# All four stages of the last query block in two halves, and side work in other turns

**Trace summary.** How to read it: one execution, slowest core, us unless ns; L and a number is a source line. 1 busy time by engine, 2 the same in 40 slices (tenths; PEclk the granted TensorE clock), 3 DMA queues, 4 the chain that set the end, 5 groups by cost and what they waited for, 6 DMA issues and landing times.

```text
span 875.7 us, 14154 instructions
## 1 busy us (share of the span) xinstructions
PE 745.8 (85%) x5340; PEld 480.0 (55%) x5340; DVE 598.3 (68%) x1062; ACT 508.8 (58%) x677; POOL 414.6 (47%) x483
## 2 busy tenths in 40 slices
PE   2776888778887788877799989889989999999995
PEld 1443343323332332323278767677778788788885
DVE  5789799899989999987257555638654664562213
ACT  2465688588886788897854456344434434443322
POOL 5032462433130504060935764547466665756663
PEclk9999799799998999999999999999999999999998
DMA  4001002100010000001000100221020011002000
GB/s 107 1 1 26 1 1 74 49 1 1 2 49 25 2 1 1 2 11 39 1 2 24 49 25 1 94 75 49 24 98 1 25 50 49 24 1 97 25 1 24
DMA packets 20162, 24.80 MB, mean 28 GB/s; under 512 B 3168, under 2 KB 18528, under 8 KB 19072
## 3 DMA queue, kind: packets, MB, share of 16 engines
q1 hardware_dynamic: 20096, 23.91, 8.7%
HBM read 20.17 MB, written 2.16 MB: 26 GB/s over the span
## 4 chain that ended last, share of the span: by engine, by line
PE 48%; DVE 31%; ACT 8%; issue 8%; POOL 4%; DMA 1%; SPq 0%; ACTq 0%; POOLq 0%; DVEq 0%
DVE pmax L854 18%; PE pair L1618 5%; PE pair L1619 5%; PE pair L1620 5%; ACT pexp L948 4%; PE pair L1078 4%; PE pair L1060 3%; PE pair L1583 3%; PE pair L1579 2%; PE pair L1580 2%; PE pair L1612 2%; PE pair L1613 2%; PE tail L1099 2%; PE tail L1651 2%; DVE bn6f L1451 1%
## 5 line engine op out<-in xcount | busy, mean ns | idle before, releaser
L854 DVE TENSOR_REDUCE pmax<-pair 128x2 f32<-128x1024 f32 (+2 forms) x290 | 304.1, 1097 | 36.6 <-PE pair L1060 23.3
L948 ACT ACTIVATE pexp<-pair 128x1024 bf16<-128x1024 f32 x273 | 272.5, 1021 | 59.1 <-PE pair L1078 26.4
L1426 DVE TENSOR_TENSOR act<-act,pair 128x512 f32<-128x512 f32 x96 | 65.7, 684 | 172.1 <-ACT act L1335 171.9
L1266 POOL TENSOR_TENSOR hid<-act,hid 128x512 fp32r<-128x512 f32 x96 | 127.1, 1325 | 83.1 <-ACT hid L1307 83.1
L1078 PE MATMUL pair<-qmt,kz 64*128 64x512 bf16 (+3 forms) x640 | 117.4, 368 | 31.4 <-DVE pmax L854 25.1
L1060 PE MATMUL pair<-kz,qt 64*128 64x512 bf16 (+3 forms) x640 | 119.2, 377 | 22.1 <-ACT pexp L948 11.9
L1307 ACT ACTIVATE hid<-act 128x512 fp32r<-128x512 f32 x96 | 60.5, 631 | 131.9 <-POOL act L1295 109.4
L686 POOL CAST qtok<-negm 128x16 bf16<-128x16 f32 (+1 forms) x17 | 4.2, 249 | 236.8 <-DVE negm L867 219.1
L1295 POOL TENSOR_TENSOR act<-act,wb 128x512 f32<-128x512 f32 x62 | 83.7, 1350 | 45.4 <-DVE act L1426 45.3
L1335 ACT ACTIVATE act<-pair 128x512 f32<-128x512 f32 x96 | 56.9, 593 | 57.9 <-PE pair L1620 35.8
L1078 PEld LDWEIGHTS pair<-qmt,kz 64*128 64x128 bf16 x640 | 35.4, 94 | 96.7 <-issue 87.4
(11 more groups left out here) (222 smaller groups left out, 1459.8 us busy)
## 6 DMA issues: line engine op xcount, KB each, us to landing
wb<-router_rows SPq DMA_DIRECT2D x8, 1024.0 KB, 4.7
stage<-in_wg SPq DMA_DIRECT2D x8, 256.0 KB, 2.7
stage<-in_wu SPq DMA_DIRECT2D x8, 256.0 KB, 3.0
stage<-in_wd SPq DMA_DIRECT2D x8, 256.0 KB, 5.2
kz<-kstack SPq DMA_DIRECT2D x12, 128.0 KB, 2.5
out_x<-x SPq DMA_DIRECT2D x3, 512.0 KB, 3.1
x<-in_x SPq DMA_DIRECT2D x4, 256.0 KB, 3.6
stage<-in_w1t SPq DMA_DIRECT2D x2, 512.0 KB, 5.4
```

Of the source, the lines that this page charges most:

```text
L854: ins = nc.vector.tensor_reduce(pmax[s % 2][:, R * t + pr:R * t + pr + 3:2, c], ps[:, :, at:at + w], AX.X, ALU.max)
L948: nc.scalar.activation(pexp[n % PEXP][:, :, 0:w], pair[score_no[it] % 3][:, :, 0:w], ACT.Exp, scale=DH ** -0.5).then_inc(S["exp_done"], 1)
L1266: g.tensor_tensor(hid[n % 3][1][:], act_s[n % 3][:], hid[n % 3][0][:].bitcast(F32), ALU.subtract).then_inc(S["lo_done"], 1)
```

**Timings so far.**

| | before |
|---|---|
| time, median of three runs | 876.5 us |
| time of the profiled execution | 877.47 us |
| its span | 875.7 us |
| busy PE, DVE, ACT, POOL | 745.8, 598.3, 508.8, 414.6 us |
| mean granted clock of TensorE | 0.963 of full speed |
| 375 to 400 us: busy PE, DVE, ACT | 20.33, 21.45, 22.70 us |
| 400 to 425 us: busy PE, DVE, ACT; clock | 17.71, 16.31, 16.31 us; 0.86 |
| 550 to 575 us: busy PE; clock | 18.35 us; 0.93 |
| 575 to 600 us: busy PE; clock | 24.64 us; 0.93 |

**Computes.**

```python
q = q * cos + rotate_half(q) * sin
k = k * cos + rotate_half(k) * sin
attn = jnp.where(causal, jnp.einsum('bikgd,bjkd->bkgij', qg, k) * D ** -0.5, lowest)
p = softmax(attn)
x = x + _layernorm(einsum('bkgij,bjkd->bikgd', p, v).reshape(b, t, H * D) @ Wo)
...
h = _layernorm(x)
x = x + _layernorm(fwht(silu(h @ W1.T) * (h @ W3.T)) @ W2.T)
...
x = x + _layernorm(_layernorm(x) @ (Wr + Wc) + bias)      # decay matrices, 256 x 256
...
h = _layernorm(x)
weights = _golden_weights(h, Wr, temperature)             # T x 8, top two if no expert is in the zone
e_out = einsum('betf,efd->betd', silu(h @ Wg) * (h @ Wu), Wd)
x = x + _layernorm(einsum('bte,betd->btd', weights, e_out))
```

**Modification.** Stages 12 to 15 are all cut into two halves of two heads, where only stage 15 was. The list of max tiles runs ahead of the exp tiles by one half there, not by one stage, and at an even rate; the last max tile stands after turn 10 of the 30 in stage 15, where it stood after turn 4. All `qmT` copies are ScalarE's, where those of the last two stages were VectorE's. The side work of attention stands at other turns. In the second list the greedy loop is replaced by a table, `HALVES`, that gives the half unit of each item, and the reciprocal root of a norm on GpSimd (`rs`) has a place of its own behind its statistics (`ls`).

```diff
--- before.py
+++ after.py
@@ -68,8 +69,8 @@
 ROPE_AFTER = 2
 KEYS = 7
 TURNS = 2
-LAST_PAIRS = 40
 LEAD = 4
+HALVED = 12
 NU0 = NB * C0
 UB = E * FC
 NU = NU0 + NB * UB
...
@@ -132,27 +133,27 @@
     return groups
 
 
-QKV_AT = {0: (1, 1, (2, 3, 4, 5)), 3: (2, 0, (1, 2, 4, 4)), 7: (3, 4, (5, 6, 7, 8))}
+QKV_AT = {0: (1, 1, (2, 3, 4, 5)), 4: (2, 1, (5, 7, 8, 9)), 7: (3, 6, (7, 8, 9, 10))}
 BESIDE = {
     0: [(1 + t + ROPE_AFTER, ("rope", 1, t)) for t in range(TB)],
     1: [(1, ("ln_stats", ("in", 2))), (2, ("ln_apply", ("in", 2))), (3, ("ln_tile", 2, 0)), (4, ("ln_tile", 2, 1))],
     2: [(2, ("ln_tile", 2, 2)), (3, ("ln_tile", 2, 3)), (3, ("ln_stats", ("in", 3)))],
-    3: [(4, ("ln_apply", ("in", 3))), (4, ("rope", 2, 0))],
-    4: [(1, ("rope", 2, 1)), (4, ("zero", 2)), (9, ("rope", 2, 2))],
-    5: [(1, ("rope", 2, 3)), (9, ("ln_tile", 3, 0)), (11, ("ln_tile", 3, 1))],
-    6: [(1, ("ln_tile", 3, 2)), (3, ("ln_tile", 3, 3)), (9, ("prep13", 0))],
-    7: [(1, ("prep13", 1)), (9, ("rope", 3, 0))],
-    8: [(1, ("zero", 3)), (3, ("rope", 3, 1)), (9, ("rope", 3, 2))],
-    9: [(2, ("rope", 3, 3)), (9, ("prep13", 2))],
+    3: [(4, ("ln_apply", ("in", 3)))],
+    4: [(4, ("zero", 2)), (9, ("rope", 2, 0)), (11, ("rope", 2, 1))],
+    5: [(1, ("rope", 2, 2)), (9, ("rope", 2, 3))],
+    6: [(1, ("ln_tile", 3, 0)), (2, ("ln_tile", 3, 1)), (9, ("ln_tile", 3, 2)), (10, ("ln_tile", 3, 3))],
+    7: [(1, ("prep13", 0)), (11, ("zero", 3))],
+    8: [(1, ("rope", 3, 0)), (4, ("rope", 3, 1)), (8, ("rope", 3, 2)), (17, ("rope", 3, 3))],
+    9: [(2, ("prep13", 1)), (9, ("prep13", 2))],
     10: [(2, ("prep13", 3)), (17, ("hadamard", 0))],
     11: [(10, ("w2T", 0, 0)), (12, ("w2lo", 0, 0)), (13, ("w2T", 0, 1)), (15, ("w2lo", 0, 1))],
     12: [(1, ("hadamard", 1)), (14, ("decay", 0))],
     13: [(1, ("decay", 1)), (5, ("w2T", 1, 0)), (7, ("w2lo", 1, 0)), (9, ("w2T", 1, 1)), (11, ("w2lo", 1, 1)),
          (14, ("decay", 2))],
     14: [(1, ("ln_stats", ("post", 0))), (3, ("ln_apply", ("post", 0))), (3, ("x1", 0)), (16, ("decay", 3))],
-    15: [(7, ("ln_stats", ("ffn", 0))), (8, ("ln_stats", ("post", 1))), (9, ("ln_apply", ("ffn", 0))),
-         (10, ("ln_apply", ("post", 1))), (10, ("x1", 1)), (11, ("x1T", 0)), (12, ("ln_stats", ("post", 2))),
-         (14, ("ln_apply", ("post", 2))), (14, ("x1", 2))],
+    15: [(12, ("ln_stats", ("ffn", 0))), (14, ("ln_apply", ("ffn", 0))), (13, ("ln_stats", ("post", 1))),
+         (15, ("ln_apply", ("post", 1))), (15, ("x1", 1)), (16, ("ln_stats", ("post", 2))),
+         (18, ("ln_apply", ("post", 2))), (18, ("x1", 2)), (18, ("x1T", 0))],
 }
 
 
@@ -168,7 +169,8 @@
     plan += [("rope", 0, t) for t in range(TB)]
     plan += [("ln_stats", ("in", 1)), ("kT", 0, 0), ("qT", 0)]
     maxima = [(s, i) for s in range(NS) for i in range(len(max_tiles(s)))]
-    begin = [maxima.index((s, 0)) for s in range(NS)] + [len(maxima)] * 2
+    units = [(s, h) for s in range(NS) for h in range(R // heads_at_once(s))]
+    begin = [maxima.index((s, h * len(max_tiles(s)) * heads_at_once(s) // R)) for s, h in units] + [len(maxima)] * 2
     issued = 0
 
     def issue_maxima(upto):
@@ -191,6 +193,7 @@
     for s in range(NS):
         qb, g = divmod(s, G)
         n = len(exp_tiles(s))
+        size = n * heads_at_once(s) // R
         groups = pv_groups(s)
         side = {}
 
@@ -200,13 +203,13 @@
 
         if s:
             at(3, ("oT", s - 1))
-            at(4, ("norm", s - 1))
+            at(3, ("norm", s - 1))
         if s + 2 < NS:
             at(max(n // 2 - 1, 1), ("qT", s + 2))
-        if g == 0 and s:
-            at(6, ("aT", qb - 1))
-            at(7, ("y", qb - 1, 0))
-            at(9, ("y", qb - 1, 1))
+        if s in (G + 1, 2 * G, 3 * G):
+            at(6, ("aT", s // G - 1))
+            at(7, ("y", s // G - 1, 0))
+            at(9, ("y", s // G - 1, 1))
         if g == 2 and qb + 1 < NB:
             at(KEYS if qb else 0, ("kT", qb + 1, 0))
             at(KEYS + 2 if qb else 1, ("kT", qb + 1, 1))
@@ -219,16 +222,14 @@
             at(i, it)
         for i in range(n):
             plan += side.get(i, [])
-            if i == 0:
+            u, iu = units.index((s, i // size)), i % size
+            if iu == 0:
                 while later:
                     plan.append(later.pop(0)[1])
             plan.append(("exp", s, i))
             for item in later:
                 item[0] -= 1
-            if s < NS - 2:
-                issue_maxima(begin[s + 1] + LEAD + (i + 1) * (begin[s + 2] - begin[s + 1]) // n)
-            else:
-                issue_maxima(begin[NS - 1] + LEAD + (i + 1 + n * (s - NS + 2)) * len(max_tiles(NS - 1)) // LAST_PAIRS)
+            issue_maxima(begin[u + 1] + LEAD + (iu + 1) * (begin[u + 2] - begin[u + 1]) // size)
             while later and later[0][0] <= 0:
                 plan.append(later.pop(0)[1])
             ended = [j for j, group in enumerate(groups) if group[-1] == i]
@@ -246,109 +247,71 @@
               ("ln_stats", ("post", NB - 1)), ("ln_apply", ("post", NB - 1)), ("x1", NB - 1)]
 
 
+HALVES = {
+    "last": (0, 2, 2, 5, 9, 11, 14, 20),
+    ("split_gu", 0): (14,),
+    ("split_gu", 1): (28,),
+    ("split_gu", 2): (32,),
+    ("split_gu", 3): (50,),
+    ("split_gu", 4): (52,),
+    ("split_gu", 5): (55,),
+    ("split_gu", 6): (78,),
+    ("split_gu", 7): (82,),
+    ("split_dn", 0): (61,),
+    ("split_dn", 1): (73,),
+    ("split_dn", 2): (80,),
+    ("split_dn", 3): (88,),
+    ("input", 1): (2, 3, 11),
+    ("input", 2): (15, 17, 28),
+    ("input", 3): (33, 37, 45),
+    ("ffn", 0): (18, 20, 21, 22, 23, 24),
+    ("ffn", 1): (35, 36, 38, 39, 41, 43),
+    ("ffn", 2): (51, 52, 52, 57, 58, 62),
+    ("ffn", 3): (67, 70, 72, 73, 74, 74),
+    ("mix", 0): (24, 27, 29, 32, 36, 36, 39, 39, 41),
+    ("mix", 1): (58, 58, 63, 65, 66, 66, 67, 70, 70),
+    ("mix", 2): (90, 91, 92, 95, 96, 97, 98, 101, 101),
+    ("mix", 3): (123, 124, 125, 128, 131, 131, 133, 134, 134),
+    ("route", 0): (42, 42, 45, 48, 50, 51, 52, 53, 55, 57, 58, 62, 64, 65),
+    ("route", 1): (74, 74, 76, 81, 83, 83, 83, 83, 84, 85, 86, 90, 90, 91),
+    ("route", 2): (103, 103, 108, 111, 113, 114, 115, 115, 117, 118, 119, 123, 123, 128),
+    ("route", 3): (136, 137, 141, 144, 146, 147, 148, 149, 150, 151, 152, 156, 156, 163),
+    ("out", 0): (98, 101, 101, 103, 105, 106),
+    ("out", 1): (131, 135, 135, 137, 138, 139),
+    ("out", 2): (161, 164, 167, 170, 178, 178),
+    ("out", 3): (195, 195, 195, 195),
+}
+
+
 def ffn_plan():
 
 
-
-
-
...
+    def norm(what, b):
+        return [[("ls", (what, b))], [("rs", (what, b))], [("lf", (what, b))]]
+
+    chain = {"last": [[it] for it in LAST_BLOCK] + [[("gate",)]]}
+    for j in range(E):
+        chain["split_gu", j] = [[("split_gu", j)]]
+    for j in range(E // 2):
+        chain["split_dn", j] = [[("split_dn", j)]]
+    for b in range(1, NB):
+        chain["input", b] = [[("ln_stats", ("ffn", b))], [("ln_apply", ("ffn", b))], [("x1T", b)]]
+    for b in range(NB):
+        chain["ffn", b] = [[("evac", b)], [("yT", b)]] + norm("f", b) + [[("add", ("f", b))]]
+        chain["mix", b] = norm("m", b) + [[("x2T", b)], [("mix", b)]] + norm("d", b) + [[("add", ("d", b))]]
+        chain["route", b] = (norm("e", b) + [[("x3T", b)], [("route", b)], [("routeT", b)], [("route_exp", b)]] +
+                             [[("weigh", b, k)] for k in range(4)] + [[("wT", b)], [("rows", b, 0)], [("rows", b, 1)]])
+        chain["out", b] = ([[("evac2", b)], [("yT2", b)]] if b < NB - 1 else []) + norm("z", b) + [
+            [("add", ("z", b)), ("store", b)]]
+    at = collections.defaultdict(list)
+    for name, groups in chain.items():
+        for items, half in zip(groups, HALVES[name]):
+            at[half] += items
     plan = []
...
     for n in range(NU + 2):
...
+        plan += ([("gu", n)] if n < NU else []) + at.pop(2 * n, [])
+        plan += ([("down", n - 2)] if n >= 2 else []) + at.pop(2 * n + 1, [])
+    assert not at
     return plan
 
 
@@ -373,6 +336,10 @@
     end_no = index_of(plan1, ("max_end",))
     last_max = [("max", s, len(max_tiles(s)) - 1) for s in range(NS)]
     last_exp = [("exp", s, len(exp_tiles(s)) - 1) for s in range(NS)]
+    exp_unit = lambda s, i: end_no[("max_end", s, i * (R // heads_at_once(s)) // len(exp_tiles(s)))]
+    unit_exps = [0] * len(end_no)
+    for _, s, i in exp_no:
+        unit_exps[exp_unit(s, i)] = exp_no[("exp", s, i)] + 1
     lnb = index_of(plan1 + plan2, ("ln_stats",))
     lnf = index_of(plan2, ("ls",))
     rs_no = {it: i for i, it in enumerate(x for x in plan1 if x[0] == "ln_apply" and (
@@ -401,7 +368,7 @@
         EARLY = [("xT", 0)] + [("qkv", 0, t) for t in range(TB)] + [("kT", 0, 0), ("qT", 0), ("kT", 0, 1)]
         in_sums = lambda it: it in EARLY and EARLY.index(it) % 2 == 1
         BY_POOL = (("rope", 0, 0),)
-        COPIES_BY_DVE = [x for x in plan1 if x[0] == "qmT" and x[1] >= NS - 2] + [("o_evac", NS - 2), ("x1T", 0)]
```

(25 more changed lines are left out.)

**Estimate beforehand.** Attention was taken as bound by exp and max tiles together, the FFNs by TensorE. Attention gives 6.1 + 2.7 - 3 - 2 = 3.8 us, the FFNs 8 us: 876.5 - 3.8 - 8 = 864.7 us, range 854 to 876 us.

**Outcome.** The kernel now needs 3.5% less time.

The kernel after takes 845.88 us (median of four runs, 844.99 to 846.39), the kernel before 876.86 us beside it: a ratio of 0.9647, with a 95% interval of 0.9628 to 0.9666. That is 31 us faster, outside the range of 854 to 876 us, and 2.6 times the forecast gain of 11.8 us. The profiled execution took 846.39 us, its span is 844.6 us.

What follows compares the result with a forecast made beforehand.

Steps and rivals of the forecast that it cites:

- Half of TensorE's 15.8 us of waits in the FFNs go, and 8 us is all they give: In the FFNs, bound by TensorE: half of its named waits counted as removed, the rest as moved, a gain of 8 us.
- the four waits that were named: TensorE's FFN waits: 7.5 us hidden tile's low part, 4.1 us split of X, 2.8 us normalised tile, 1.4 us router's weights.
- GpSimd's roots and the weight splits: In the FFN side work: the table gives both places of their own, within the 8 us of removed TensorE waits.
- The shorter tail: Behind attention's last max tile: 19 exp tiles instead of 25, 6.1 us, and TensorE's wait for normalised rows gone, 2.7 us.
- the 2.7 us wait for the normalised rows: In attention's tail: TensorE's wait for the first FFN's rows should go, as their transposes stand several turns behind the norm.
- the six exp tiles: In attention's tail: six exp tiles of 1.02 us move under the max tiles, taking 6.1 us off.
- What the halves cost: In attention: 3 us for three more stages in halves and 2 us for VectorE idling in stage 11.
- the extra tiles: Three more halved stages each bring one more exp tile, max tile, join and copy: 1 us a stage, 3 us.
- the idle time in stage 11: In stage 11, with 15 max tiles beside 21 exp tiles, VectorE idles a little: 2 us.
- The prediction's case for a slower kernel: Hand-over from maxima to exp tiles exposed at eight halves, 1.5 us each; TensorE's expert waits only moved: 882 us; slower 0.13.

**Why the prediction was wrong.**

The direction was right and the size was not: 11.8 us were forecast and 31 us came. The main cause of the outcome is the new table for the FFN side work. With the old FFN list in its place and all else new the kernel took 864.0 us, against 845.9 us: 18 of the 31 us. The side turns of attention's earlier stages give 7 us more. Stages 11 to 15, with the halves and the new turns of the last stage, gave 8 us; the halves alone made the kernel 8 us slower. By the traces before and after, three terms make up the 19 us that the forecast lacks: the FFNs (8 us forecast, 16.1 us found), the side turns ahead of stage 11 (nothing, 7 us) and stages 11 to 15 (3.8 us, 8.0 us).

- **Half of TensorE's 15.8 us of waits in the FFNs go, and 8 us is all they give: near for the waits, wrong for the price.** The share of one half was a guess: the four waits that were named fell from 15.8 to 5.2 us, and TensorE's idle time between units 16 and 45 (of the 96 of both FFNs) from 13.6 to 5.6 us, which happens to be the 8 us of the forecast. The step that failed is the price: a wait was counted by its own length. TensorE's busy time for the same units also fell, by 8.3 us. Nine matmuls fewer are in the records, about 2 us by their spacing of 0.23 us; most of the rest is the clock, by an estimate from the following rows. Three stretches of the kernel before (stretch, length, busy time of PE, PEld, DVE, ACT and POOL with the counts, then the granted clock, the DMA share and GB/s):

```profile
523.70:527.10 3.40, 3.39 (x15) 2.85 (x15) 2.31 (x3) 2.57 (x5) 1.91 (x2) 0.51 0.00 0
557.90:561.30 3.40, 3.18 (x10) 2.20 (x11) 1.46 (x2) 2.98 (x6) 2.69 (x4) 0.50 0.00 0
574.90:578.30 3.40, 2.94 (x13) 2.94 (x14) 1.00 (x2) 0.00 (x0) 1.93 (x2) 0.51 0.51 159
```

  They are at 1.2 GHz, the lower of the two levels, and each begins about at the end of a stall: TensorE had waited 3.58 us for a hidden tile up to 523.0 us, 3.35 us for another up to 558.1 us and 3.66 us for X, the transposed activations, up to 575.4 us. The 24 matmuls of the mix, which start there, took 4.45 us, where after the change they took 3.03 us. A mean clock of 0.96 over 140 us is 5.6 us lost; after the change it is 1.00. That this follows from the shorter waits is argued and not shown by itself: after the change the longest stall there is 2.4 us and the clock stayed full behind it, but in a kernel like the one after, with only stage 15 cut in halves, a stall of 2.4 us at the same matmul was followed by 3.4 us at the half clock, and the FFNs took 407.1 us against 406.5. The Trainium skill, "TensorE: Matmul & The Clock Gate", in "Part 1: The HAM clock gate", says that the throttled clock is the default and that activity releases it; the trace agrees, with 0.50 and 0.51 behind the three stalls and matmuls 0.43 us apart that are 0.23 us apart again once TensorE has worked on. The Trainium skill, in the section "Terms" of that page, prices time at the lower clock as that time times one minus the ratio, an estimate of 5.1 us for the 10.2 us of these three stretches.

- **What made the waits.** The prediction named GpSimd's roots and the weight splits together. The roots are not it: moved back behind their statistics they cost 1 to 2 us, which the times do not tell from nothing. The splits, moved back together with two row broadcasts, cost 8 us by the time and 9 us by the trace. Moved forward on the old list they gave 6 us by the time and 4 us by the trace. So by the traces they and the new places of the norm chains need each other for about 5 us, and by the times for 2 us, which lies inside the intervals. One mechanism is plain. SyncE's queue before, and after (start, us, engine, line, operation):

```profile
560.85 0.34 SPq L1219 DMA_DIRECT2D router_rows<-wT  x1
562.69 0.82 SPq L1228 DMA_DIRECT2D wb<-router_rows  x2
563.55 2.27 SPq L1214 DMA_DIRECT2D stage<-in_wd  x4
```

```profile
525.65 0.88 SPq L1183 DMA_DIRECT2D stage<-in_wd  x2
541.82 0.35 SPq L1188 DMA_DIRECT2D router_rows<-wT  x1
543.30 0.82 SPq L1197 DMA_DIRECT2D wb<-router_rows  x2
```

  Before, the load of the expert down weights stood in SyncE's list behind the store and the broadcast of the router's rows, where the queue sat for 41.5 us:

```profile
SPq L1219 <- ACT wT L1307: 41.5, 1, 41.5
```

  It went out only with the broadcasts, at 563.6 us. ScalarE stood still for it, with a tile of X behind it in its own list:

```profile
ACT wd L1307 <- DMA stage<-in_wd: 4.3, 1, 4.3
```

  and TensorE then for that tile, 3.7 us. After, half of the load goes out at 525.7 us, ahead of them. With the splits and broadcasts back at their old places a wait for X, of 4.9 us, and 3.4 us at the half clock came back. Which single place makes the rest of the gain wasn't tried.

- **Side turns before the last block: left out of the sum, worth 7 us.** The prediction counted nothing for them and gave no reason. With them put back the kernel took 853.7 us; its traced execution, the fastest of four, shows 4 us of it. The gain is in stages 3 (20.3 to 16.2 us) and 7 (29.5 to 26.4 us), which held the projection of the next token block; it now stands in stage 4, and two turns later in stage 7. Stages 4 to 6 give 1.2 us back. TensorE's wait before, in stage 3:

```profile
PE tail L1017 <- DVE att L879: 3.0, 1, 3.0
```

  VectorE, before and then after, in stage 3:

```profile
87.42 0.17 DVE L802 RECIPROCAL rsb<-sdb 128x4 f32<-128x4 bf16 x1
91.22 3.49 DVE L854 TENSOR_REDUCE pmax<-pair 128x2 f32<-128x1024 f32 x3 [3.64 <-PE pair L1060]
```

```profile
87.30 0.17 DVE L770 RECIPROCAL rsb<-sdb 128x4 f32<-128x4 bf16 x1
87.39 4.74 DVE L822 TENSOR_REDUCE pmax<-pair 128x2 f32<-128x1024 f32 x4
```

  VectorE's row maxima bound this part. TensorE stood for 3.0 us at a projection, whose tile waited for VectorE to write the attention output, and ran two projections before the next scores; VectorE had then idled 3.6 us. With the projections in the next stage it goes straight on.

- **The shorter tail: right, 8.8 us forecast and 9 us found.** From the join of the last maxima to VectorE's first work in the FFNs it took 30.6 us before (409.35 to 439.92) and 21.4 us after (403.57 to 424.94), and the 2.7 us wait for the normalised rows is gone. The two terms show apart, too: with the new turns and only the last stage halved the same stretch took 27.1 us (404.42 to 431.50), so the turns gave 3.5 us and the six exp tiles 5.7 us, where 2.7 and 6.1 us were forecast.

- **What the halves cost: over-estimated at 5 us, but a worse danger missed.** The join of the last maxima came 5.8 us earlier, with 7.0 us gained before stage 11, so the extra tiles and the idle time in stage 11 cost about 1 us. The missed part is the side work that stands ahead of the last hand-over. With the halves alone stage 15 took 50.1 us, where it took 39.1 us before and 34.8 us after. Of the 15.3 us against the kernel after, 6.3 us came before the last join: two norms of side work, some 6 us of VectorE's time, stood among the last max tiles. The other 9.0 us came behind it: the last query copy waited behind 9.4 us of residual work on GpSimd, and TensorE stood still for 8.3 us. Its clock was at half from 409.8 to 426.9 us, so it had fallen before that wait. The prediction's case for a slower kernel spoke of a hand-over of 1.5 us at each of eight halves and named 882 us (by its own figures 876.5 + 12 = 888.5 us); in fact the last hand-over did it. What the halves of stages 12 to 14 are worth in all with the new turns stays open: with only the last stage halved the time is 3 us longer, less than the intervals tell apart.

**What to carry to other kernels.**

Price a stall of TensorE by what its clock may do behind it, too: here a wait of 3.7 us was followed by a mix that took 4.45 instead of 3.03 us. When a static list is reordered, follow every engine's own list across the new place, the DMA queue's too: a load behind a semaphore wait of 41.5 us is not a prefetch, and a 0.2 us copy behind 9.4 us of side work stopped TensorE for 8.3 us. Pieces of such a change can't be judged one by one from a single side: the same halves belong to a kernel that is 31 us faster, and alone cost 8 us.

**What the runs showed of the hardware.**

- One group of 24 matmuls (128x128 by 128x256) took 4.45 us, mostly inside a stretch at the half clock, and 3.03 us at full clock. In the kernel with the halves alone, the 8.3 us wait lies in a stretch of 25 us with a mean clock of 0.70. One stall of 2.4 us at the same matmul was followed by the full clock in the kernel after and by 3.4 us at the half clock in the kernel with only stage 15 in halves.
- GpSimd took 3.64 us for four bf16 tiles of 128x256 in a TENSOR_SCALAR, 0.91 us each, and VectorE 0.87 us for the same kind of work on four (subtracting the mean), 4.2 times as fast.
- A load of four pieces of 256 KB, issued together with the two 1 MB broadcasts, kept ScalarE waiting 4.3 us in the kernel before and 5.5 us with the splits back; issued ahead of them, its first half caused no such wait.
